# Decoder block on one core: where the key maxima stand among the FFN rests, and where two FFN chunks stand among the attention products

### What is the reference?

```python
x = x + attn_part(layernorm(x))      # linear attention and FFN
x = x + cross_part(layernorm(x), ctx)
x = x + moe_part(layernorm(x))       # 16 experts, top 2, inner width 176

# attn_part(batch): 4 heads of 64, 128 random features
q, k, v = heads(batch@Wq)*dh**-.25, heads(batch@Wk)*dh**-.25, heads(batch@Wv)
phi(z)  = exp(z@omega.T - |z|^2/2 - max(...)) / sqrt(128) + 1e-6
attn    = causal(phi(q) @ phi(k).T) @ v / (row sum + 1e-6)
h       = layernorm(batch + attn @ Wo) * gamma + beta
out     = relu(h @ W1 + b1) @ W2 + b2          # inner width 1024
# cross_part: one head of 256, softmax(q @ k.T / 16) @ v, k and v from ctx
```

### Which lines change?

On DVE the order hidden(2), hidden(3), row_max(2), row_max(3) becomes hidden(2), row_max(2), hidden(3), row_max(3). On TensorE, chunks 0 and 1 of the second FFN product for the second half of the tokens, which stood behind the product of key and query features, stand ahead of the product of probabilities and values; chunks 2 and 3 stay.

```diff
                 if a is not None:
                     turn_phi(0, qpT_ps)
                     turn_phi(2, kpT_ps)
+                if f is not None and not last_ffn:
+                    ffn_out(1, 0, 2)
                 if b is not None:
                     pe.wait_ge(prT_ready, b + 1)
                     pe.wait_ge(v2_ready, b + 1)
...
                         mm(ps[:, h, 0:S], kpT[:, h, 0:P], qpT[:, h, :])
                         mm(ps[:, h, S:ATW], kpT[:, h, P:S], qpT[:, h, P:S]).then_inc(aT_ps, 1)
                 if f is not None and not last_ffn:
-                    ffn_out(1, 0, FC // 2)
+                    ffn_out(1, 2, FC // 2)
...
                 if last_ffn:
                     rest(v2[1], bank(6), v2[0], v2_hi, b + 1, v2_ready)
-                if f is not None and not last_ffn:
-                    hidden(2)
-                    hidden(3)
-                if a is not None:
-                    row_max(2)
-                    row_max(3)
+                for g in (2, 3):
+                    if f is not None and not last_ffn:
+                        hidden(g)
+                    if a is not None:
+                        row_max(g)
```

### What does the profiler show before the change?

How to read it: one execution, slowest core, us unless ns; L and a number is a source line. 1 busy time by engine, 2 the same in 40 slices (tenths; PEclk the granted TensorE clock), 3 DMA queues, 4 the chain that set the end, 5 groups by cost and what they waited for, 6 DMA issues and landing times.

```text
span 940.3 us, 19852 instructions
## 1 busy us (share of the span) xinstructions
PE 821.2 (87%) x5656; PEld 737.8 (78%) x5657; DVE 611.1 (65%) x1711; ACT 394.6 (42%) x1070; POOL 406.8 (43%) x583
## 2 busy tenths in 40 slices
PE   6899999999999999999999999986429998888840
PEld 6788999899989998999989999976317877766730
DVE  4446687877878777878787778766465554444520
ACT  5252553634526436245264462532334443333420
POOL 4212134344352533534434435235464456546661
PEclk9799999999999999999999999987559999999985
DMA  8960145172460642725517336086324665656657
GB/s 266 342 217 2 55 170 193 56 247 104 143 236 24 233 158 89 247 71 176 211 36 247 127 120 236 13 257 162 83 66 90 116 105 98 101 91 108 106 59 196
DMA packets 89602, 132.88 MB, mean 141 GB/s; under 512 B 6432, under 2 KB 54240, under 8 KB 89312
## 3 DMA queue, kind: packets, MB, share of 16 engines
q1 hardware_dynamic: 62944, 99.82, 31.9%
q0 software_dynamic: 14848, 19.41, 12.4%
q10 hardware_dynamic: 11776, 13.24, 5.1%
HBM read 37.42 MB, written 99.23 MB: 145 GB/s over the span
## 4 chain that ended last, share of the span: by engine, by line
PE 43%; ACT 15%; DVE 13%; issue 10%; DMA 8%; POOL 6%; ACTq 1%; SPq 1%; POOLq 0%; DVEq 0%
PE ps L656 37%; DMA row_sums<-narrow,sidx 7%; ACT phi L1066 5%; PE ps L663 4%; ACT fT_hi L1079 4%; ACT relu_v L1080 3%; POOL row_sums L647 3%; DVE nmax L1386 1%; DVE xrow_full L1421 1%; DVE smax L1428 1%; DVE row_max_of L1430 1%; DVE prT_lo L1281 1%; ACT pr L1122 1%; ACT qT_hi L1101 1%; DVE stat L1263 1%
## 5 line engine op out<-in xcount | busy, mean ns | idle before, releaser
L647 POOL DMA_INDIRECT row_sums<-narrow,sidx x80 | 124.8, 1560 | 97.9 <-DVE sidx L1611 55.7
L656 PE MATMUL ps<-e_sb,narrow 128*128 x320 | 113.0, 477 | 17.6 <-DVE narrow L1593 15.7
L656 PEld LDWEIGHTS ps<-e_sb,narrow 128*128 128x128 f32 x320 | 55.9, 195 | 38.5 <-issue 21.7
L1066 ACT ACTIVATE phi<-ps,nmax 128x128 f32<-128x128 f32 x256 | 71.3, 379 | 21.0 <-DVE nmax L1386 20.9
L656 PE MATMUL ps<-w_hi,fT_hi 128*128 128x256 f32 x256 | 78.2, 306 | 0.1
L656 PE MATMUL ps<-hT_hi,w_hi 128*128 128x256 f32 x256 | 73.3, 286 | 1.5 <-DVE hT_lo L1281 1.5
L1281 DVE TENSOR_TENSOR fT_lo<-relu_v,fT_hi 128x512 fp32r<-128x512 f32 x64 | 54.9, 858 | 27.4 <-ACT relu_v L1080 27.4
L656 PE MATMUL ps<-hT_hi,w_lo 128*128 128x256 f32 x256 | 72.5, 283 | 0.0
L656 PE MATMUL ps<-hT_lo,w_hi 128*128 128x256 f32 x256 | 72.5, 283 | 0.0
L656 PE MATMUL ps<-w_hi,fT_lo 128*128 128x256 f32 x256 | 72.2, 282 | 0.0
L656 PE MATMUL ps<-w_lo,fT_hi 128*128 128x256 f32 x256 | 72.1, 282 | 0.0
(11 more groups left out here) (269 smaller groups left out, 2699.0 us busy)
## 6 DMA issues: line engine op xcount, KB each, us to landing
expert_rows<-zero_rows SPq DMA_DIRECT2D x16, 4352.0 KB, 15.9
narrow<-expert_rows ACTq DMA_DIRECT2D x80, 136.0 KB
e_sb<-in_E SPq DMA_DIRECT2D x4, 1408.0 KB, 11.5
X<-in_x SPq DMA_DIRECT2D x16, 256.0 KB, 3.0
ctx_raw<-in_ctxT SPq DMA_DIRECT2D x16, 256.0 KB, 16.0
row_sums<-X SPq DMA_DIRECT2D x16, 256.0 KB, 2.2
raw_w<-in_W SPq DMA_DIRECT2D x2, 1024.0 KB, 6.8
e2a_lo<-in_E SPq DMA_DIRECT2D x1, 2048.0 KB
```

The lines of the kernel that those rows point to most:

```text
L647: pool.indirect_dma_start(sum_dram, bass.IndirectOffsetOnAxis(sidx[:, u:u + 1], 0), yg[:, u, :], None, compute_op=ALU.add).then_inc(scatte ...
L656: return pe.matmul(out_, lhsT, rhs, start=start, stop=stop)
L1066: last = act.activation(phi[:, g, h, :], ps[:, g, h * M:(h + 1) * M], ACT.Exp, bias=nmax[:, g, h:h + 1])
```

### What were the times without the change?

| what | value |
|---|---|
| median of 3 runs | 940.09 us (938.54 to 945.49) |
| profiled execution | 942.03 us, span 940.3 us |
| TensorE (PE) busy in the span | 821.2 us (87%) |
| DVE / ACT / POOL busy in the span | 611.1 / 394.6 / 406.8 us |
| from 200 to 300 us: PE, DVE, ACT busy | 97.96, 79.05, 51.53 us |
| from 500 to 600 us: PE, DVE, ACT busy | 98.60, 79.96, 48.60 us |
| granted TensorE clock, 90 to 600 us | 1.00 |

### What did the forecast say?

TensorE sets the pace in the 14 full turns: 0.64 us of shown idle time plus up to 0.3, less about 0.1, net 0.7 us times 14 is 9.8 off 940.1, about 930.5 us; range 926.5 to 936.5.

### Did it help?

Run time went down by 1.6%.

The changed kernel takes 926.25 us (924.75 to 928.38, 6 runs) against 940.06 us before (938.54 to 945.49, 6 runs): 13.8 us less, a ratio of 0.9841 with a 95% interval from 0.9817 to 0.9864. The forecast was 930.5 us with a range from 926.5 to 936.5.

The account below looks back on a forecast made before the run.

Parts of the forecast that it names:

- Where TensorE lost time: TensorE in the 14 full turns: waits for phi, 0.2 us, and prT_lo, 0.4 us, both behind DVE's key maxima.
- the last rest hardly moves: DVE's last FFN rest: a maximum of about 0.65 us fills the idle 0.70 us ahead, hardly moving the rest.
- the forecast's way to a slower kernel: Last rest slips, TensorE waits for fT and masked products: about 0.9 us per turn against 0.7 gained, ending near 943.
- What a wait costs: TensorE's two waits per turn: 0.20 + 0.44 = 0.64 us of shown idle time freed, and up to 0.3 more.
- a restart from an empty pipe: TensorE's overlapping matmuls restart from an empty pipe after a wait: up to 0.3 us more gain per turn.
- the two chunks cover what is left: TensorE ahead of the product with the values: two chunks, six matmuls, 0.7 us, cover the remaining wait.
- What is given back behind the masks: Masks on DVE and normalisation behind them: only two chunks cover the masks, about 0.1 us per turn taken back.

### Why the forecast of 930.5 us fell short of the gain

**Where TensorE lost time: right.** The forecast said that TensorE waited twice per turn, for the key features phi and for prT_lo (the rest of the transposed probabilities of the cross attention), and that both hung on key maxima that DVE took behind both FFN rests. With the maxima between the rests, and nothing else changed, the kernel took 926.28 us, as fast as the whole change at 926.25. That is the main cause: DVE had an idle 0.70 us ahead of its last rest, a maximum of 0.68 us fits into it, ACT starts phi without its 1.36 us of idle time, and the whole chain up to prT_lo ends about 1.0 us earlier in the turn (1.71 us after the first phi transpose instead of 2.71).

**That the last rest hardly moves: right, and narrowly.** It starts as soon as its input is there. With both maxima ahead of it, it came 0.35 us too late for TensorE and the turn grew from 36.97 to 37.33 us. This was the forecast's way to a slower kernel; it did not come about with one maximum.

**What a wait costs: the step that failed.** The forecast took the idle time that the matmul row shows, 0.20 and 0.44 us, allowed up to 0.3 us more for a restart from an empty pipe (of which its sum used 0.16), and after a deduction settled on 0.7 us per turn, 9.8 us in all. The turn became 1.06 us shorter, from 38.03 to 36.97 us, and the fourteen full turns gave 14.1 us together. Between the first phi transpose and the product with the values stood 2.77 us before; the same transposes take 1.67 us in the changed kernel, so the two waits held 1.10 us, which is more than the 0.64 that was shown and more than the 0.94 with the whole allowance. The idle time of the weight loads had that number all along: 0.68 us for prT_lo and 0.43 us for phi per turn, 1.10 us together. What the matmul row hides is the overlap of bars: in the changed kernel the train of 16 transposes is drawn with 1.91 us, while the matmul behind it starts 1.67 us after its start. So the first 0.24 us of a wait behind transposes lie under their bar, and 0.20 + 0.24 and 0.44 + 0.24 give the 0.43 and 0.68 us of the weight loads. The same 0.24 us lie between the 0.11 and 0.35 us of the kernel with both maxima ahead of the last rest, where the matmul row marks no wait and the turn is still 0.36 us longer. A slow restart plays a small part at most: the first matmul behind the wait for prT_lo holds its follower off for 0.22 us instead of 0.12 (413.63 to 413.85), but the first one behind the transposes does so for 0.20 us without a wait (402.30 to 402.50). The Trainium skill, "Perfetto Trace Analysis", section "Identifying the Most-Contended Engine", says that matmul busy time does not tell how close a kernel is to roofline, as pipelined TensorE instructions look smaller in the trace, and names MFU and the busy time of weight loads instead. The traces here agree that the matmul row flatters: 97.96 us in 100 looked nearly full, with 90.95 for weight loads, which rose to 94.58.

**That the two chunks cover what is left: hardly anything is left.** With the DVE order alone prT_lo ends at 402.74 us and its product starts at 402.80, only 0.07 us later than behind a train of transposes without a wait. By themselves, with the old DVE order, the chunks do work: 934.63 us, 0.53 us per turn, because they stand where the wait for prT_lo was. On top of the DVE order they bring 0.03 us per turn and no change in the median. They do give prT_lo 0.76 us of slack.

**What is given back behind the masks: nearly right in size, but in another place.** The forecast deducted 0.1 us per turn, as the masks on DVE could not start much earlier. They start 5.01 instead of 5.86 us after the first phi transpose, and TensorE starts the product with the masked features 1.13 us earlier (7.23 instead of 8.36 us), so that the masks cost nothing; 0.07 us are lost at the transposes of attn behind it, where 1.06 remain. With all four chunks ahead of the product with the values, that product comes 0.7 us later, the normalised rows of the router come late, and the turn is 37.69 us: there the slack of DVE is at its end.

**The sum.** 940.1 less 9.8 is 930.3, which the forecast wrote as about 930.5. With the weight load row's 1.10 us and the deduction of 0.1, it would have been 1.0 us times 14, or 14 us, and 926 us.

### What carries over to other kernels?

Price a wait of TensorE by the idle time of its weight loads, or from start to start against the same train elsewhere in the trace, and not by the gap in the matmul row: here the gap gave 0.63 us where 1.06 were to be had, and once no wait was marked where 0.36 were lost. Look upstream of a wait before covering it: one reordering that used DVE's own hole removed two waits of TensorE, but for 0.07 us, and the cover that was added beside it brought 0.03 us per turn. Two edits aimed at the same wait do not add up.

### What did the runs show that was not expected?

The profiled pair differs by 16.4 us in the span, more than the medians, and 1.4 us of this arise up to the end of the first turn. The product of key and query features in the first turn took 4.52 us in the profile before, where the mean granted clock from 24 to 34 us was 0.83, a mix of its two levels of 1.2 and 2.4 GHz, and 2.85 us with the DVE order alone, where it was 1.00, the upper level. TensorE was busy for 7.41 and 7.88 of these 10 us. The order of that work is the same in both, since the first turn has no FFN. From 34 to 44 us the clock was 0.77 and 0.64. In the four stretches of 10 us from 24 to 64 us it was 0.83, 0.77, 0.72 and 1.00 before. An estimate from these means, with the lower level as 0.5, gives 13.6 us at the lower level in the profile before; the same working gives 17.2 us with the chunks alone, and 10.2 us in each of the four kernels with the new DVE order. The first turn, from phi stage to phi stage, takes 46.6 and 47.9 us with the old order and 44.4 to 44.7 us with the new one. Half of the extra time at the lower level, 1.7 and 3.5 us, is about what these two are longer by. Whether the DVE order has a part in it, or only chance, one profile of each kernel does not show, and this stays open. TensorE in the first turn, before and then with the DVE order alone:

```profile
28.83 4.52 PE L656 MATMUL ps<-qpT,kpT 128*128 128x256 f32 x16 [1.51 <-DVE kpT L1471]
```

```profile
28.75 2.85 PE L656 MATMUL ps<-qpT,kpT 128*128 128x256 f32 x16 [1.04 <-DVE kpT L1470]
```

The later turns, in contrast, repeat closely: from the sixth on they take 37.99 to 38.06 us before and 36.96 to 37.00 us after, so that 0.1 us per turn can be read there, which a comparison of whole executions hardly shows.
